# Squared norms in the layer-1 mixing: Gram matrix for the queries, ScalarE's squares for the keys

### Which function is being tuned?

```python
scale = KD ** (-0.25)                        # KD = M = 256, H = 8
q = (einsum('bsd,dhk->bshk', inputs, Wq) + bq) * scale
k = (einsum('bsd,dhk->bshk', inputs, Wk) + bk) * scale
v = einsum('bsd,dhk->bshk', inputs, Wv) + bv
def _phi(x, proj):
    u = einsum('bshd,md->bshm', x, proj)
    sq = 0.5 * sum(square(x), axis=-1, keepdims=True)
    return exp(u - sq) * (1.0 / sqrt(M)) + EPS_ATT
phi_q, phi_k = _phi(q, proj), _phi(k, proj)
kv = einsum('bshm,bshk->bhmk', phi_k, v)
z = einsum('bshm,bhm->bsh', phi_q, phi_k.sum(axis=1))
attn = einsum('bshm,bhmk->bshk', phi_q, kv) / z[..., None]
attn_out = einsum('bshk,hkd->bsd', attn, Wo) + bo
```

### What was edited?

The roles of keys and queries are exchanged in the choice of M, in `kernels` (which columns the second chunk skips), in `features` and in the call of `norms`. The key sums follow two slots behind the tile, and the end of a head's sums and the product KO come one slot earlier.

```diff
-        SUMS, TURN, OUT, ADD = 3, 3, 6, 7
+        SUMS, TURN, OUT, ADD = 2, 3, 6, 7
...
-        A_KEEP, KO_MADE, KO_KEPT = T + 2, T + 4, T + 4
+        A_KEEP, KO_MADE, KO_KEPT = T + 1, T + 3, T + 4
...
-        def key(g):
-
-            return g // HEAD * T + g % HEAD
...
                         for kc in range(KC):
-                            if m == "k":
+                            if m == "q":
                                 ins = nc.tensor.matmul(UP[:, 1, c * KD:(c + 1) * KD - c * 128], WT[:, kc, c * 128:c * 128 + 128],
...
                     for c in range(KC):
-                        lo = c * 128 if is_key(g) else 0
+                        lo = 0 if is_key(g) else c * 128
                         ins = nc.tensor.matmul(ZU[0:P, g % 3, lo:512], XNT[:, c, n * P:n * P + P], M[g // T % 3][:, c, lo:512],
...
-                    if m == "k":
+                    if m == "q":
                         nc.scalar.activation(M[j % 3][:, 0, 128:KD], UP[:, 1, 128:KD], ACT.Copy, scale=2.0)
...
-                    if is_key(g):
-                        act.wait_ge(nb_ready, key(g) + 1)
+                    if query(g) is not None:
+                        act.wait_ge(nb_ready, query(g) + 1)
                     else:
                         act.wait_ge(zu_ready, g + 1)
                     if g >= 4:
                         act.wait_ge(phi_used, g - 3)
-                    if not is_key(g):
+                    if is_key(g):
                         nc.scalar.activation(squares[:], ZU[0:P, g % 3, 0:KD], ACT.Square, scale=QSCALE * 0.5 ** 0.5,
...
                     h, i = g // HEAD, g % HEAD
-                    if is_key(g):
+                    if query(g) is not None:
                         norms(g)
                     if query(g - ADD) is not None:
                         add(query(g - ADD))
```

### Where does the old version spend its time?

How to read it: one execution, slowest core, us unless ns; L and a number is a source line. 1 busy time by engine, 2 the same in 40 slices (tenths; PEclk the granted TensorE clock), 3 DMA queues, 4 the chain that set the end, 5 groups by cost and what they waited for, 6 DMA issues and landing times. The chain is left out here.

```text
span 3080.8 us, 39341 instructions
## 1 busy us (share of the span) xinstructions
PE 2523.5 (82%) x11427; PEld 1579.2 (51%) x11427; DVE 1871.2 (61%) x4566; ACT 1072.5 (35%) x2685; POOL 1600.4 (52%) x1707
## 2 busy tenths in 40 slices
PE   3789577786698759999999999999977885938993
PEld 2434222235476336566666656565645774625562
DVE  6666476766783216878887878788877886010001
ACT  2256233331222322434334242524332664412320
POOL 2667667764200126777777777777725532033233
PEclk9889777888699879999999999999986997968996
DMA  4446456652000345657667566666632000116553
GB/s 157 155 160 212 160 190 199 204 180 73 23 1 0 117 132 165 222 190 229 202 211 229 186 225 200 214 211 213 199 129 65 1 1 23 48 43 186 188 190 116
DMA packets 211741, 450.54 MB, mean 146 GB/s; under 512 B 47501, under 2 KB 128308, under 8 KB 207077
## 3 DMA queue, kind: packets, MB, share of 16 engines
q0 software_dynamic: 94720, 276.02, 29.1%
q1 hardware_dynamic: 112668, 168.13, 15.7%
q10 hardware_dynamic: 4160, 4.10, 0.4%
HBM read 304.71 MB, written 143.32 MB: 145 GB/s over the span
## 5 line engine op out<-in xcount | busy, mean ns | idle before, releaser
L2403 PE MATMUL ZU<-M,XNT 128*125 128x512 f32 (+1 forms) x1600 | 708.9, 565 | 1.3 <-ACT M L2499 1.3
L492 POOL DMA_INDIRECT G<-normalised_rows,SRC x416 | 408.2, 981 | 207.3 <-issue 118.8
L2403 PEld LDWEIGHTS ZU<-M,XNT 128*125 128x125 f32 x1600 | 294.6, 187 | 216.4 <-issue 194.0
L2525 ACT ACTIVATE PHI<-ZU,nb 125x256 f32<-125x256 f32 x400 | 188.2, 474 | 438.8 <-DVE nb L2591 424.0
L2132 POOL DMA_INDIRECT kv<-keys_and_values,SRC x272 | 270.9, 996 | 84.7 <-issue 82.0
L517 DVE SCALAR_TENSOR_TENSOR G<-G,SAME 128x256 f32<-128x256 f32 x416 | 202.1, 486 | 120.1 <-DMA G<-normalised_rows,SRC 90.4
L2125 POOL DMA_INDIRECT X<-queries,DST x208 | 203.5, 978 | 129.9 <-issue 59.1
L2125 POOL DMA_INDIRECT q<-queries,DST x208 | 206.1, 991 | 71.5 <-issue 59.7
L2446 PE MATMUL UP<-KO,PQT 128*125 128x257 f32 x800 | 208.8, 383 | 9.6 <-DVE ACC L2604 8.1
L2414 PE MATMUL AP<-PHI,XN 125*128 125x256 f32 x800 | 205.6, 378 | 0.0
L2414 PEld LDWEIGHTS AP<-PHI,XN 125*128 125x128 f32 x800 | 151.5, 189 | 69.7 <-issue 11.6
(11 more groups left out here) (439 smaller groups left out, 5127.7 us busy)
## 6 DMA issues: line engine op xcount, KB each, us to landing
running_sums<-G SPq DMA_DIRECT2D x104, 512.0 KB
running_sums<-kv SPq DMA_DIRECT2D x34, 1088.0 KB, 6.4
running_sums<-X SPq DMA_DIRECT2D x18, 1088.0 KB
G<-normalised_rows,SRC POOLq DMA_INDIRECT x416
keys_and_values<-OUT SPq DMA_DIRECT2D x25, 253.9 KB
kv<-keys_and_values,SRC POOLq DMA_INDIRECT x272, 4.6
rows_by_expert<-zeros SPq DMA_DIRECT2D x8, 500.0 KB
XR<-rows_by_expert SPq DMA_DIRECT2D x8, 500.0 KB
```

The costliest lines, as they stand in the source:

```text
L492: self.nc.gpsimd.indirect_dma_start(out=self.G[:, t, :], out_offset=None, in_=self.table, in_offset=bass.IndirectOffsetOnAxis(ap=self.k.SR ...
L2403: ins = nc.tensor.matmul(ZU[0:P, g % 3, lo:512], XNT[:, c, n * P:n * P + P], M[g // T % 3][:, c, lo:512], start=(c == 0), stop=(c == KC - ...
L2525: nc.scalar.activation(PHI[b][:], ZU[0:P, g % 3, KD:512], ACT.Exp, bias=nb[:, b:b + 1]).then_inc(phi_ready, 1)
```

### How long did it take before?

| what | before |
|---|---|
| median of three runs | 3079.05 us (3076.14 to 3079.1) |
| the profiled execution's own time | 3082.58 us |
| its span in the profile | 3080.8 us |
| TensorE matmuls busy over the span | 2523.5 us (82%) |
| VectorE busy | 1871.2 us (61%) |
| ScalarE busy | 1072.5 us (35%) |
| GpSimd busy | 1600.4 us (52%) |
| ZU matmuls (L2403), first and last start | 1154.9 and 2274.4 us |
| window 1570 to 1710 us: TensorE, VectorE, ScalarE, GpSimd busy | 138.95, 114.77, 53.00, 104.33 us |
| TensorE idle before the UP matmuls (L2446), of it for ACC (L2604) | 9.6 us, 8.1 us |
| VectorE waiting for the exponentials of the edges (L2184) | 81.3 us, 47 times |
| VectorE's reciprocal and addition of a query tile (L2598, L2604), mean | 165 and 484 ns |

### What was expected?

VectorE was to bound the query tiles, 3.12 against TensorE's 2.60 us: 18 x 0.52 = 9.4 us, less 2.8 us of buffering, 6.6 us a head, 53 us in eight heads. Forecast 3130 us, range 3092 to 3168.

### Did it help?

Slower: a run takes 2.2% more time than it did.

The changed kernel takes 3148.56 us (median of four, 3146.32 to 3150.67) against 3079.07 us (3076.14 to 3083.33) in the runs beside it: a ratio of 1.0224, 95% interval 1.0207 to 1.0242, or 69.5 us more. The profiled execution has a span of 3148.9 us, with a mean granted clock of 0.908 against 0.902 before.

A forecast was written before the change was run, and what follows sets the result against it.

The forecast's parts named there:

- TensorE's work adds to zero over a head: Layer-1 mixing: keys become 0.21 us dearer each and queries cheaper, so TensorE's sum over a head is zero.
- VectorE idles among the keys and has no room among the queries: The norm, 0.435 us busy, leaves key tiles and joins query tiles with additions; edge pieces cannot move to the key half.
- VectorE's pace among the query tiles: Query half: an edge step with norms takes VectorE 23.4 us, 3.12 us a tile, while TensorE needs 2.60.
- that condition: Query half: if the waits for the exponentials shrink, the loss is nearer 20 us than 53 us.
- The buffering: Query tiles: buffers absorb about one tile, 2.8 us, of the 9.4 us lag, leaving 6.6 us a head.
- The rivals: Layer-1 mixing: earlier key sums and KO, norm's delay ahead of the exponential, or moved columns alone cost the time; no chances given.
- The norm's delay ahead of the exponential: Query half: this delay costs the time whatever VectorE's load; 3140 us or more with pieces moved; no chance given.
- the way to 3072 us: Query half: buffers and addition-free tiles absorb VectorE's lag, and 10 us of waits before L2446 go; chance of faster 0.08.

### Why was the prediction right in direction and mechanism, and 19 us low in size?

**The main cause.** In the query half VectorE became slower than TensorE. There it now takes 3.07 us a tile (two steps of the edge work, with the additions and norms of 15 tiles, in 46.08 us; a step with seven tiles went from 20.36 to 22.11 us), while TensorE's own work for a query tile fell from 2.81 to 2.59 us. TensorE then waited for VectorE to free one of the two buffers of output tiles: its idle time in front of these matmuls rose from 9.6 to 63.4 us, and with what each of 80 waits costs beside its idle time (about 0.23 us) that is an estimated 68 of the 69.6 us by which the stage grew. Three runs show that it is VectorE's load in that half: the changed kernel with only three of a head's 40 edge pieces taken from the query half to the key half took 3102.53 us (idle 18.9 us); with the norms left out altogether it took 3075.72 us (idle 6.2 us), where the 25 key tiles of all heads took the same 607.3 us and the whole difference of the stage, 75.2 us, lay among the query tiles; and the kernel before, with three edge pieces brought into the query half and nothing else changed, took 3100.91 us (idle 20.4 us).

**TensorE's work adds to zero over a head: right.** The prediction had the shorter matmuls pass from the key tiles to the query tiles at no cost in the sum. The ZU matmuls were busy 708.9 us before and 707.8 us after. Two of a tile's four matmuls go from 592 to 485 ns, 0.21 us a tile. The Trainium skill, "FP8 and Floating Point Precision", "TensorE Precision Notes", counts four passes through the array for true FP32; at the granted clock of 1.00 (2.4 GHz) 128 columns then come to an estimate of 4 x 128 / 2.4 = 213 ns, if a pass takes one column in each clock period. By that rule, the trace agrees, with 2.81 - 2.59 = 0.22 us. As foretold, the 0.21 us is paid in the key tiles and not gained in the query tiles: with the columns moved alone the key halves took 37.8 us more and the query halves only 23.6 us less, and the kernel took 3096.09 us, 13 us more, although the sum of the work is zero.

**VectorE idles among the keys and has no room among the queries: right.** The pieces of the edge work are tied to tile numbers, so they did not follow into the half with room. VectorE was busy 31.32 of 40 us among the keys and 33.01 us among the queries; it is 22.97 and 34.68 us after. Its share of the whole span hardly moves, 61% to 59%, and names neither the stretch nor the limit. The Trainium skill, "Perfetto Trace Analysis", "Optimization Strategy", says that the most contended engine can change from one regime of a kernel to another; the windows agree, with two regimes of some 75 us that alternate eight times.

**VectorE's pace among the query tiles: close, partly by luck.** It was forecast at 3.12 us a tile and measured at 3.07 us over 15 tiles. Two errors hid in it and cancelled. The wait for the edge exponentials was kept at 1.5 us a step, and was 0.47 us in both steps, 0.14 us a tile less. The norm was priced at 0.36 us to the start of the next instruction, which is what it takes (0.35), but the idle time ahead of it was left out: 0.18 to 0.23 us ten times in the two steps, behind a piece's drain or for the features of the tile, and once 0.66 us for the features, 0.17 us a tile. The prediction also said that the loss would be nearer 20 us if the waits for the exponentials shrank. They did, from 62.9 to 13.0 us over all query halves, and the loss was 69.6 us: that condition was priced wrong.

**The buffering: the term that was mis-sized.** The prediction took 18 x 0.52 = 9.4 us a head for VectorE's lag and took off one tile, 2.8 us, for what the two buffers of output tiles would absorb: 6.6 us a head. With the measured pace the first figure is 18 x (3.07 - 2.59) = 8.6 us. Against the run without norms, whose stage took 1113.9 us (1150.8 to 2264.7), the changed kernel lost 75.2 us, 9.4 us a head. So the buffers gave back nothing, and nearly 1 us came on top. The reason is seen in TensorE's timeline: the first query tiles carry no outputs and follow each other 1.72 us apart (ZU at 1683.47, 1685.19 and 1686.91 us), while VectorE has a norm and its share of pieces for each. When the first output is due, VectorE is already behind: it begins the norm of a tile at 1694.20 us whose features TensorE had begun at 1689.50 us, and only then adds the first output tile. So the third output product of the head, the first one that can find both buffers taken, waits 1.45 us at 1695.42 us; over the eight heads the third products waited 9.4 us and the fourth 9.9 us, where in the kernel before these two waited 1.4 us in all. Eight heads at 9.4 us, less the 5.6 us (1119.5 - 1113.9) by which the stage of the kernel before was longer than without norms, are the 69.6 us; the prediction had no term for what the kernel before loses already.

**The rivals.** With the key sums and the KO product put back to their old slots the kernel took 3147.46 us: they are not part of it. The norm's delay ahead of the exponential, whatever VectorE's load, is ruled out as the main cause by the run with three pieces moved, which keeps that delay and gained 46 us. The norm moved alone took 3116.38 us, 33 us more, and the columns moved alone 13 us more; together they cost 64 to 69 us, which fits one margin of VectorE that both parts use. That buffers would absorb the lag and the 10 us of present waits would go as well, the way to 3072 us that the prediction named (3079 less 10 is 3069), did not happen: the idle time in front of the output products rose to 63.4 us.

### What carries over to other kernels?

Where a pipeline passes through halves with different work, sum each engine's time per tile for each half, drains and waits included, and compare it with the limit engine's time in that half; a sum over both is of use only if static program order lets the work slide between them. Look also at what lag the partner engine brings along when its part begins: a buffer takes up a lag once, and only if it is not used up by then. An exchange that shortens the limit engine in one half and puts work on its partner in the same half pays twice. If an engine must take on work in one half, move some of its free work to the other with it: three of 40 pieces gave back 46 of the 69 us here.

### What was not expected of the hardware and its queues?

Moving work off ScalarE shortened a wait of VectorE. The edge exponential stands in ScalarE's program behind a whole slot's features, and VectorE, in its own program order, stands in front of the next piece until it comes. At the same place of the fourth head's query half it waited 1.52 us in the kernel before, 0.87 us with the columns moved, and 0.06 us in the kernel without norms, where ScalarE has no square to take there; over all query halves 62.9, 47.2 and 36.5 us. The kernel without norms was 7 us faster than the kernel before (ratio 0.9975, 0.9960 to 0.9990), though it also leaves out the norms' work, so this is no price of the wait. The Trainium skill, "Perfetto Trace Analysis", "Optimizing Scalar/DVE Operations", suggests moving work from a saturated VectorE to ScalarE. The measured direction agrees with it, since in the query half the opposite exchange cost 33 us here, but this wait shows that the place of the work in ScalarE's order counts as well as its amount.

The stage's total hides this: VectorE's idle time for these exponentials rose from 81.3 to 128.9 us with the change, while it fell from 62.9 to 13.0 us in the query halves, in which VectorE is the limit. The rest is in the key halves, where TensorE was busy 40.00 of 40 us in the stretch that was read.

A wait on TensorE costs more than the idle time that the profile gives it: 1.68 us for an idle time of 1.45 us. Of the 0.23 us, 0.16 us is the overlap with the matmuls before it, which is lost (they are shown to take 0.38 us, and without a wait the next ones start 0.22 us after them), and 0.07 us that the four matmuls behind the wait take longer (1.10 against 1.03 us).
